# Adding the attention mask of one layer with matmuls of 64 contraction rows instead of 128

## The edit

The mask is added by four matmuls of 64 rows in place of two of 128. Weights are the halves of the identity, and both heads' banks are written at once from the two halves of the rows. The first two matmuls add keys 0 to 63 to the first head and keys 64 to 127 to the second. The other two use a second identity with its column halves changed over and a second mask with its row halves changed over, and add the halves that are missing. The second mask is loaded by two DMAs as bytes and converted by VectorE. Its bytes and its bf16 form lie in the SBUF region of layer 1's weights, so the DMAs wait until the last batch of layer 1 has ended; they are issued behind the DMAs of the maxima of one later stream, in the same queue.

```diff
@@ SBUF
+        identsw = sb("identsw", [P, P], BF16)
...
+        at = W_AT[1]["mod"]
+        swap_u = w[:, at:at + TT * N // 4].bitcast(U8)
+        smask_sw = w[:, at + TT * N // 4:at + TT * N // 4 + TT * N // 2].bitcast(BF16)
@@ DMA queue (SyncE)
+            def swapped_mask():
+                sp.wait_ge(*is_read("M", 1, B - 1, "m2"))
+                for r in (0, HALF):
+                    sp.dma_start(swap_u[r:r + HALF, :], a["smaskT"][HALF - r:2 * HALF - r, :]).then_inc(loaded_late, 16)
...
                 if "Y" in body and body["Y"][0] in FULL:
                     m_rows(*body["Y"])
+                if body.get("R") == (2, 0):
+                    swapped_mask()
@@ TensorE, attention
                         if l == 3:
-                            for u in range(2):
-                                mm = pe.matmul(pair[:, u * N:(u + 1) * N], identb[:, :],
-                                               smask[:, (TT + kt) * N:(TT + kt + 1) * N], start=False, stop=True)
+                            for eye, mask in ((identb, smask[:, (TT + kt) * N:(TT + kt + 1) * N]),
+                                              (identsw, smask_sw[:, kt * N:(kt + 1) * N])):
+                                for u in range(2):
+                                    half = slice(u * HALF, (u + 1) * HALF)
+                                    mm = pe.matmul(pair[:, u * N:(u + 1) * N], eye[half, :], mask[half, :],
+                                                   start=False, stop=eye is identsw)
                         mm.then_inc(*filled(*key))
@@ VectorE, second prologue
                 dve.tensor_copy(identb[:, :], ident[:, :])
+                for r in (0, HALF):
+                    dve.tensor_copy(identsw[:, r:r + HALF], ident[:, HALF - r:2 * HALF - r])
@@ VectorE, rest
                 if (l, b) == (2, 1):
-                    dve.wait_ge(loaded_late, 16 * 3)
+                    dve.wait_ge(loaded_late, 16 * 5)
+                    dve.tensor_scalar(smask_sw, swap_u, 1.0, -MASKED, ALU.subtract, ALU.mult)
                     dve.tensor_scalar(smask[:, :], smask_u[:, :], 1.0, -MASKED, ALU.subtract, ALU.mult)\
                        .then_inc(smask_set, 1)
                     dve.wait_ge(smask_set, 1)
```

## What the kernel has to compute

```python
def _attn(q, k, v, mask):
    scale = 1.0 / np.sqrt(HD)
    s = jnp.einsum('bqhd,bkhd->bhqk', q, k) * scale
    s = jnp.where(mask, s, jnp.finfo(s.dtype).min)
    a = jax.nn.softmax(s, axis=-1)
    return jnp.einsum('bhqk,bkhd->bqhd', a, v)

q = jnp.concatenate([q1, q2], axis=1)   # rope applied to both halves of the sequence
k = jnp.concatenate([k1, k2], axis=1)
v = jnp.concatenate([v1, v2], axis=1)
self_out = _attn(q, k, v, attn_mask[None, None]).reshape(b, s, d) @ attn_out_W
x = x + g_msa * self_out
```

## Baseline

| what | value |
| --- | --- |
| time, median of 3 | 1863.61 us (1862.02 to 1863.94) |
| profiled execution, its own time | 1863.14 us |
| profiled execution, span | 1861.1 us |
| TensorE matmul busy | 1496.5 us, 80% of the span, 9244 instructions |
| VectorE busy | 1206.5 us, 65% |
| ScalarE busy | 780.6 us, 42% |
| GpSimd busy | 317.5 us, 17% |
| granted TensorE clock, mean | 0.862 of full speed |
| exp of the scores, L1084 | 384 of 1023 ns |
| score matmuls, L820 | 768 of 412 ns, 170.2 us busy together |
| mask matmuls, L825 | 222 recorded of 256, 391 ns, 71.5 us busy together |

### Profiler output for the unedited kernel

How to read it: one execution, slowest core, us unless ns; L and a number is a source line. 1 busy time by engine, 2 the same in 40 slices (tenths; PEclk the granted TensorE clock), 3 DMA queues, 4 the chain that set the end, 5 groups by cost and what they waited for, 6 DMA issues and landing times.

```text
span 1861.1 us, 25833 instructions
## 1 busy us (share of the span) xinstructions
PE 1496.5 (80%) x9244; PEld 638.0 (34%) x9278; DVE 1206.5 (65%) x4079; ACT 780.6 (42%) x940; POOL 317.5 (17%) x397
## 2 busy tenths in 40 slices
PE   4877988887877777777778887888889898998976
PEld 3112232333434444343333323333332332323243
DVE  5978766534247788889798777667567665664141
ACT  0053545463224334143454553545444344455513
POOL 2001111112121323212212111021212102101020
PEclk8588889898888788687896997989999898999987
DMA  6102010000000001001002010020100102000000
GB/s 215 51 3 54 18 37 1 3 1 1 10 1 28 1 1 42 11 1 52 3 1 53 33 33 21 1 54 1 54 1 17 38 1 54 1 1 9 6 6 6
DMA packets 23367, 42.93 MB, mean 23 GB/s; under 512 B 5883, under 2 KB 16187, under 8 KB 22856
## 3 DMA queue, kind: packets, MB, share of 16 engines
q1 hardware_dynamic: 22664, 36.17, 7.1%
q10 hardware_dynamic: 576, 5.11, 0.7%
HBM read 30.18 MB, written 11.08 MB: 22 GB/s over the span
## 4 chain that ended last, share of the span: by engine, by line
PE 51%; DVE 28%; ACT 13%; issue 5%; POOL 1%; DMA 1%; SPq 1%; DVEq 0%; ACTq 0%; POOLq 0%
DVE mx L1591 7%; PE ps L837 7%; ACT ptc L1152 5%; PE ps L820 4%; PE ps L1011 4%; PE ps L728 4%; PE ps L998 3%; PE ps L825 3%; PE ps L913 3%; PE ps L924 2%; ACT pt L1084 2%; DVE ps L1588 2%; PE ps L851 2%; PE ps L665 2%; PE ps L678 2%
## 5 line engine op out<-in xcount | busy, mean ns | idle before, releaser
L1084 ACT ACTIVATE pt<-ps 128x1024 f32<-128x1024 f32 x384 | 386.7, 1023 | 433.7 <-PE ps L820 263.4
L1591 DVE TENSOR_REDUCE mx<-ps 128x1 f32<-128x512 f32 x512 | 322.1, 681 | 84.0 <-PE ps L728 82.4
L728 PE MATMUL ps<-kstack,qstack 48*128 48x512 bf16 x768 | 230.2, 442 | 48.3 <-DVE mx L1591 25.1
L1588 DVE CUSTOM_DVE_ANT_0 ps<-ps,smask 128x512 f32<-128x512 f32 x256 | 171.5, 713 | 76.9 <-PE ps L728 76.5
L837 PE MATMUL ps<-pt,vs 128*18 128x512 f32 x1536 | 216.2, 637 | 0.4 <-ACT pt L1084 0.4
L820 PE MATMUL ps<-qstack,kstack 51*128 51x512 bf16 x768 | 170.2, 412 | 43.2 <-ACT pt L1084 14.2
L728 PEld LDWEIGHTS ps<-kstack,qstack 48*128 48x128 bf16 x768 | 52.3, 95 | 266.1 <-issue 127.8
L1613 DVE TENSOR_REDUCE cmx<-ps 128x8 f32<-128x616 f32 x96 | 75.9, 795 | 76.5 <-PE ps L889 38.1
L1661 DVE RECIPROCAL mrden<-ps 128x32 f32<-128x32 f32 x32 | 11.3, 354 | 144.0 <-PE ps L851 144.0
L1689 DVE TENSOR_TENSOR x<-ps,x 128x512 f32<-128x512 f32 x48 | 33.1, 690 | 108.2 <-PE ps L1011 82.4
L924 PE MATMUL ps<-e,kwide 64*77 64x512 f32 x384 | 93.4, 604 | 3.8 <-ACT ptc L1152 2.4
(11 more groups left out here) (244 smaller groups left out, 2426.0 us busy)
## 6 DMA issues: line engine op xcount, KB each, us to landing
qk_parts<-split SPq DMA_DIRECT2D x72, 128.0 KB, 2.4
qstack<-qk_parts SPq DMA_DIRECT2D x48, 96.0 KB
kstack<-qk_parts SPq DMA_DIRECT2D x48, 96.0 KB
qstack<-qk_parts SPq DMA_DIRECT2D x48, 64.0 KB
kstack<-qk_parts SPq DMA_DIRECT2D x48, 64.0 KB
w<-in_w ACTq DMA_DIRECT2D x1, 1856.0 KB, 10.1
w<-in_w ACTq DMA_DIRECT2D x1, 1728.0 KB, 14.0
qstack<-qk_parts SPq DMA_DIRECT2D x48, 32.0 KB
```

The costliest lines, as they stand in the source:

```text
L728: pe.matmul(take(*key)[:, :], qstack[r:r + STACK_Q, j * N + t * P:j * N + (t + 1) * P], kstack[r:r + STACK_Q, j * N:(j + 1) * N], start=Tr ...
L1084: act.activation(pt[:, o_p:o_p + 2 * N], bank_of(*key)[:, :], ACT.Exp, scale=SCALE)\
L1588: dve.tensor_tensor_reduce(bank[:, :], bank[:, :], smask[:, t * N:(t + 1) * N], 1.0, TAKEN, ALU.add, ALU.max, m1).then_inc(*emptied(*key))
L1591: dve.tensor_reduce(m1, bank[:, :], AX_X, ALU.max).then_inc(*emptied(*key))
```

## Timing with the edit

Change in run time: -0.41%.

The kernel after takes 1854.81 us (median of 6 runs), the kernel before 1863.55 us (6 runs). The ratio is 0.9959, 95% interval [0.9944, 0.9974]: faster by 7.6 us, 4.8 to 10.4 us. That is 0.4% of the time, small but clear of the spread. The profiled execution took 1855.63 us, with a span of 1853.8 us and a mean granted clock of 0.860.

What follows compares the result with a forecast made beforehand. TensorE was taken to set the pace from 1354 to 1760 us; 1863.6 - 12 (form changes removed) + 3 (second mask) = 1854.6 us. It predicted 1855 us, 8 times in 10 between 1846 and 1865.

Steps and rivals of the forecast that it cites:

- the change between matmuls on half the rows and matmuls on all rows: Layer-3 attention steps on TensorE: each change between half-row pairs and all-row matmuls costs about 0.1 us.
- The prediction's way to the other side: Mask pairs: each half-row pair waits about 0.1 us for its weight loads, giving about 1879 us; slower had 0.14.
- Streams: Mask matmuls: two half-row pairs replace two full matmuls, still two streams, 0.44 us, so halving rows gains nothing itself.
- What was removed: TensorE's attention steps: 13 us between scores and mask over 128 steps, plus 3 us behind the mask; 16 us.
- the 30 that the prediction had: Perhaps 30 steps where a half-row pair follows the mask, each losing another 0.1 us, 3 us.
- What reached the end: Of 16 us removed, 0.75 reaches the end, 12 us, as some steps wait for ScalarE or VectorE anyway.
- The price of the second mask: VectorE: about 2 us waiting for loads behind the maxima's, 1.1 us converting 2048 more columns; 3 us added.
- The sum: Whole kernel: 1863.6 us before, less 12 for the matmuls, plus 3 for the second mask, 1854.6 us.

## Review

### Why the prediction was right

**The main cause is the change between matmuls on half the rows and matmuls on all rows, about 0.1 us each time.** The prediction named this change and read its price from two places of the trace. The kernel before paid it between the scores (51 rows) and the mask (128 rows) in each of 128 steps: their starts lay 0.322 us apart in the median where a stream of 512 columns takes 0.226 us, so 0.096 us. The kernel after has 0.226 us there. The proof is a pair of kernels that add a small matmul with a single zero column between scores and mask: on all rows the kernel took 1873.4 us, on half the rows 1853.9 us. The 19.5 us between them are the price of one change there and one back in each of 128 steps. The Trainium skill, "TensorEngine Tiling (Array Packing)", section "Key Properties", says that changing the tiling mode drains the TensorEngine while changing only the tile does not; the 0.096 us and the two zero-column kernels agree with that. That the engine drains in this time is the page's account; the trace shows the wait, not what fills it.

**It is not the length of the weight load.** The loads of the scores', the mask's and the values' weights take 93 to 98 ns in the records, about as long as the wait, so the one could be taken for the other. In the kernel before, the load for the first full-row mask matmul itself starts 0.318 us behind the scores (median of 128 steps), so TensorE waits first and loads then, and the matmul starts 4 ns behind the load. In the kernel after, the load for the first mask pair starts 0.011 us behind the scores, and the pair 0.216 us after it. New weights alone cost nothing of the kind: in the kernel before, the next start came 0.216 us behind a mask matmul where it was another matmul of 128 rows and 128 columns with other weights, and 0.309 us behind it where it was a values matmul, with 18 columns. The prediction's way to the other side was that each half-row pair waits about 0.1 us for its own weight loads behind another half-row pair, and the kernel takes 1879 us. It fell with this: the two mask pairs follow each other after 0.220 us.

**Streams: right.** The prediction said that two pairs of half-row matmuls take the two streams of two full ones, so that half the rows bring nothing by themselves. Two full-row matmuls started 0.226 us apart, the two pairs 0.220 us, and the step from the scores to what follows the mask lost 0.10 us in the median.

**What was removed: 16 us predicted, 15.5 us measured, by a slightly different count.** Summed over the 128 steps, the time from the scores' start to the first matmul behind the mask fell from 117.4 to 101.9 us. The change behind the mask went away in 41 steps, where a pair of half-row matmuls comes next (0.312 us before, 0.215 us after), and not in the 30 that the prediction had. In 9 steps, where an ordinary full matmul comes next, one was added (0.216 us before, 0.308 us after), which the prediction left out.

**What reached the end: 0.75 predicted, 0.63 in the traces.** The prediction let 12 of its 16 us through, since some steps wait for ScalarE or VectorE anyway. The stretch from the first to the last mask matmul shrank by 9.8 us, from 404.0 to 394.2 us, with a granted clock of 0.95 in both. Part of the rest was given back as TensorE waited for others ahead of the next scores. What its score matmuls of layer 3 and their weight loads waited for, in total us and times, before and after:

```profile
  ACT pt L1084: 21.5, 34
  issue: 20.9, 41
  ACT ptc L1152: 6.9, 9
  DVE cmx L1613: 4.6, 10
  ACT gact L1175: 0.8, 1
```

```profile
  ACT pt L1099: 22.0, 34
  issue: 17.4, 36
  ACT ptc L1167: 8.5, 13
  DVE cmx L1630: 8.1, 14
  ACT gact L1190: 3.0, 4
```

Waits for VectorE's maxima of the cross attention (cmx) grew by 3.5 us, for ScalarE's ptc by 1.6 us and gact by 2.2 us. The wait for the scores' own exp (pt) hardly changed, and the gaps that no wait explains (issue) fell by 3.5 us. The sums count matmuls and weight loads apart, so they tell which waits grew and not how many microseconds came back. Over whole runs the share is looser: with the second mask prepared in both, the kernel with full-row mask matmuls took 1864.4 us and the one with half-row mask matmuls (and the harmless zero column on half the rows) 1853.9 us, 10.5 us apart.

**The price of the second mask: 3 us predicted, 3.7 us in the trace, uncertain in the time.** The prediction had the loads wait behind those of the maxima's rows, which was right: issued at 1124.70 us, awaited until 1127.92 us, a wait of 2.44 us where 2 were predicted, and 1.23 us of conversion where 1.1 were. With the second mask prepared and never used the kernel was 3.0 us slower than before (-0.2 to 6.1). With the mask copied off VectorE's path the local 3.7 us vanished but the kernel took 1854.1 us, no less than the kernel after can be told from. The traces tell a little more. From the reciprocal just ahead of the conversion to the same reciprocal of the next batch VectorE takes 110.0 us in the kernel before (1126.28 to 1236.28 us) and 113.7 us in the kernel after (1124.60 to 1238.30 us), so none of the 3.7 us is caught up in that batch. The other traces agree: 112.6 to 113.6 us with the preparation in place, 110.1 us where the mask was copied off VectorE's path. From there to the first mask matmul the traces of all kernels differ among themselves by as much as is sought (115.3 to 119.1 us). How much of the 3.7 us reaches the end stays open.

**The total is right by luck in its last digits.** The sum was 1854.6 us and the median 1854.8 us. But the gain in the mask's stretch was 9.8 us where 12 were counted, and the second mask cost 3.7 us where 3 were, and with these two terms the sum is 1857.5 us. Nothing in the change accounts for the 2.7 us between that and the measured time. In the two traces the kernel after reaches the reciprocal ahead of the conversion 1.7 us earlier than the kernel before, which the change does not explain, and the single runs of one kernel spread over several us (the kernel after from 1853.7 to 1861.1 us).

### What to carry to other kernels

On TensorE count the changes of form (how many rows and columns of the array a matmul uses) as well as streams: here each cost 0.09 to 0.10 us, almost half a bf16 stream of 512 columns (0.22 us). A small matmul of another form in a chain of equal ones pays it twice, as the zero column on all rows did. If an operation must add to what half-row matmuls wrote, split it in two half-row parts that write different PSUM banks at once: here the streams stayed equal and the changes went. Count what the second operand costs to prepare, here 3.7 us on VectorE. Look also at what follows, since a matmul that used to share the form of its successor may now be the odd one.

### What the runs showed of the hardware

- Matmuls on different halves of the rows started out of program order: with the order first head's two mask matmuls, then second head's two, the second head's first matmul started before the first head's second in all 128 steps, though it stands behind it in the program; mostly it started 3 to 4 ns after the first head's first and 0.22 us ahead of the first head's second. The Trainium skill, "TensorE: Matmul & The Clock Gate", section "Step-by-step: what each phase is for", says that the matmuls themselves stay in program order; for two halves of the rows this run shows otherwise, and the measurement decides.
- Ahead of a full-row matmul that follows a half-row pair, the load of its weights waited as well: it started 0.318 us behind the pair, while the load for another half-row pair started 0.011 us behind it (medians of 128 steps).
- A single-column matmul on half the rows between two pairs made a step about 0.02 us longer and changed the kernel's time by nothing that can be measured; with the column on all rows the kernel took 19.5 us more than that, in 128 steps.
